# VectorE takes the first add of each unit's softmax sums, and GpSimd's adds reach one tile further

## The chip, the cores and the metric

One core of a Trainium2 chip runs the whole program. The metric is the device time of one execution in microseconds, the median of three runs. The core's engines run at the same time and are kept in order by semaphores: TensorE (PE) multiplies, VectorE (DVE), ScalarE (ACT) and GpSimd (POOL) work elementwise, SyncE (SP) issues the transfers.

## The reference

A transformer block over 8 sequences of 1024 rows with 512 columns, in float32: attention with 16 heads of 32, a residual and a layer norm, a gated feed-forward stage with weights and activations quantised to a 4-bit grid, again a residual and a layer norm.

```python
result = embeddings @ w_qkv
scores = jnp.einsum('bnqd,bnkd->bnqk', q, k) / jnp.sqrt(jnp.float32(h))
probs = jax.nn.softmax(scores, axis=-1)
ctx = jnp.einsum('bnqk,bnkd->bnqd', probs, v)
...
x = _layernorm(x + _L0_attn_ref(x, L0_attn_w_qkv), axis=-1)
x = _layernorm(x + _L0_ffn_ref(x, L0_ffn_w_gate, L0_ffn_w_up, L0_ffn_w_down), axis=-1)
```

The change touches the denominator of the softmax alone: for each query and head, the sum of the exponentials over all 1024 keys.

## The kernel before

A first phase quantises and turns the weights. Then a loop of two passes takes four sequences (batches) in each pass: eight batches in all, each with an attention stage of eight units and a feed-forward stage of eight tiles of rows.

A unit is one group of four heads and one half (512) of the queries. It has eight steps, one for each tile of 128 keys. In a step TensorE makes four blocks of scores (L1531, one for each head, 128 keys by 512 queries), ScalarE takes their exponentials into the tile's buffer (L1265, 128 x 4 x 512 f32), and TensorE multiplies them with the values into one accumulator (L1546, four narrow f32 matmuls, 32 columns of weights each). There are three buffers for exponentials (`BUFS = 3`), so tile t+3 is written where tile t stood; one of them and some sums lie in the tensor `wd`, two in `arena`.

Softmax needs each query's largest score first. TensorE makes those scores for the next unit ahead of time (L698, 32 blocks of 128 x 512 a unit, counted here from 0 to 31) and VectorE reduces each to its maximum (L604). They go through a ring of four PSUM buffers R, which projections of later groups (L678, L688), turned tiles of x (L668) and the sums share. `MAX_STEPS = (5, 5, 5, 5, 5, 4, 3, 0)` gives the number of blocks for each step: step 2 holds the numbers 10 to 14.

The sum of the exponentials is made in two ways. GpSimd adds the first tiles into an accumulator `acc`, in two halves of two heads each (L1150, two adds of 128x1024 f32 a tile): tile 1 onto tile 0, then tiles 2 to 6 (in a batch's last unit to 4), as `POOL_SUMS` says. Accumulators alternate: `x1` and `spill` in even units, parts of `wd` in odd ones (the profile calls `x1` by the name `x`). TensorE then sums over the keys with matmuls by a matrix of ones (L710): one block of four narrow f32 matmuls for `acc` and one block for each tile that GpSimd left out. This "sum" job of unit u stands in step 2 of unit u+1, after that step's second maximum (number 11) and ahead of two tiles of values. The sum of a batch's last unit comes after its steps.

The order on every engine is written out by hand: `unit_jobs` gives each step six places with their jobs, and each engine's `units` walks through them. An engine takes its instructions in this order and waits at the first one whose semaphore isn't there. Three waits are touched. The sum waits for GpSimd's last add of the unit (`pool_sum`). An exponential of tile t+3 waits until tile t has been read by GpSimd or, for tiles that GpSimd leaves out, by the sum. GpSimd's first add of a unit waits until the accumulator is free, which is after the sum of the unit before last.

Of the kernel before, what the change touches and what calls it, by code (L numbers as in the profile page):

```python
# [32 lines left out]
ALU = mybir.AluOpType  # L33
# [6 lines left out]
TILES = S // P  # L40
# [46 lines left out]
QUARTERS = 4  # L87
POOL_SUMS = [TILES - 2] * (UNITS - 1) + [TILES // 2]
MAX_STEPS = (5, 5, 5, 5, 5, 4, 3, 0)
# [158 lines left out]
def post_ln_block(nc, x_in, w_qkv, w_gate, w_up, w_down, out):  # L248
    ctx = ExitStack()
    with ctx:  # L250
# [173 lines left out]
        exp_done = sem("exp_done")  # L424
        pv_done = sem("pv_done")
        pool_sum = sem("pool_sum")
        ctxT_done = sem("ctxT_done")
# [39 lines left out]
        def sums_done(u, t, i):  # L467

            return 2 * (sum(pool_sums(v) for v in range(u)) + t - 1) + i + 1

# [567 lines left out]
        with nc.Fori(0, B // BATCHES) as n_loop:  # L1038
            with nc.Block() as block:
# [79 lines left out]
                def _(pool):  # L1119
# [17 lines left out]
                    def sum_probs(u, t, i):  # L1137
                        s, hs = TILES * u + t, slice(2 * i, 2 * i + 2)
                        pool.wait_ge(exp_done, GROUP * s + 2 * i + 2)
                        if t == 1:  # L1140
                            if u >= 2:
                                pool.wait_ge(ring_full, ring.full(("sum", u - 2, 0)))
                            if u >= UNITS and u % UNITS == 0:
                                for par in range(2):
                                    pool.wait_ge(stored[par], 16 * TILES // 2 * (u // UNITS))
                            first = probs_of(s - 1)[:, hs, :]
                        else:
                            pool.wait_ge(pool_sum, sums_done(u, t - 1, i))
                            first = acc[u % 2][i]
                        nc.gpsimd.tensor_tensor(acc[u % 2][i], first, probs_of(s)[:, hs, :], ALU.add).then_inc(pool_sum, 1)  # L1150

# [27 lines left out]
                    def units(b):  # L1179
                        for u in range(UNITS * b, UNITS * (b + 1)):  # L1180
                            first, ends = u == UNITS * b, u == UNITS * (b + 1) - 1
                            for t in range(1, pool_sums(u) + 1):
                                if ends and t == pool_sums(u):
                                    inverse_deviation("x", TILES * b)
                                for i in range(2):
                                    sum_probs(u, t, i)
                                if t == (ADD_TILE_LAST if ends else ADD_TILE) and not first:
                                    add(u - 1)
# [26 lines left out]
                def _(act):  # L1215
# [16 lines left out]
                    def probs_free(s, i):  # L1232
# [3 lines left out]
                        u, t = divmod(s, TILES)  # L1236
                        if t <= pool_sums(u):
                            act.wait_ge(pool_sum, sums_done(u, max(t, 1), i))
                        else:
                            act.wait_ge(ring_full, ring.full(("sum", u, 0)))  # L1240
# [110 lines left out]
                def _(dve):  # L1351
# [9 lines left out]
                    def context_out(u):  # L1361
# [4 lines left out]
                        if u >= 1:  # L1366
# [5 lines left out]
                            ALU.mult).then_inc(ctx_done, 1)  # L1372

                    def moments(name, i, src, free):

# [14 lines left out]
                    def units(b):  # L1390
                        last = UNITS * (b + 1) - 1
                        for (u, t), jobs in zip(steps_of(b), vector_steps(steps_of(b))):
                            if (u, t) == (last, LN_MOMENTS):
                                dve.wait_ge(added, last)
                                first_moments(TILES * b)
                            for kind, a, j in jobs:
                                if kind == "proj3":
                                    projected_low(a, j)
                                elif kind == "max":
                                    maximum(a, j)  # L1400
                                elif kind == "neg":
                                    maxima_transposed(a)
# [290 lines left out]
```

## Time and profile before

| | us |
|---|---|
| median of three runs | 3924.18 (3923.32 to 3925.02) |
| profiled execution | 3922.93 |
| its span on the core | 3921.3 |
| TensorE busy | 3744.5 (95%) |
| VectorE busy | 3024.0 (77%) |
| GpSimd busy | 2232.0 (57%) |
| ScalarE busy | 1709.7 (44%) |
| VectorE maxima (L604), 2080 of them | 1316.9 |

The span runs from the first to the last instruction; the profiled execution's own time has 1.6 us around it. Busy is the time in which an engine had an instruction running; matmuls are pipelined, so a row's length is longer than its distance to the next row. In the timeline a row is one instruction or a run of alike ones on one engine (xN); an idle time ahead of it stands in brackets, with what ended it. The profile shows two records for each f32 matmul, so a block of four is x8, and two blocks that read the same tensors are x16. A time in a timeline is the distance from the span's start. The rows are those of the first batch, whose units 0 to 7 begin at about 192, 221, 252, 285, 319, 352, 388 and 424 us.

### The profile page before, as it was taken

How to read it: one execution, taken by the hardware profiler on the slowest of the kernel's cores; microseconds unless marked ns; L12 is line 12 of the kernel's file. 1: busy time of each engine (PE TensorE's matmuls, PEld its weight loads, DVE VectorE, ACT ScalarE, POOL GpSimd, SP SyncE). 2: the span in 40 equal slices, each digit the busy share in tenths (PEclk: the TensorE clock that was granted, in tenths of full speed). 3: DMA queues.
4: the chain of work that ended last, by engine and by line, in shares of the span. 5: the costliest groups of instructions: out<-in, count | busy, mean ns of one | idle time of the engine just before them, and what ended most of it. 6: DMA issues, size and time to landing. Idle time of an engine off the chain costs nothing. (4 is left out here: it accounts for less than half of the span.)

```text
span 3921.3 us, 61535 instructions
## 1 busy us (share of the span) xinstructions
PE 3744.5 (95%) x22853; PEld 1727.3 (44%) x22853; DVE 3024.0 (77%) x5075; ACT 1709.7 (44%) x3085; POOL 2232.0 (57%) x1427
## 2 busy tenths in 40 slices
PE   3599999999999999999999999999999999999999
PEld 2244454344544355443544445434454334544354
DVE  9876787678876688667877678767887668866787
ACT  2166423663246532555226542366424553255522
POOL 1298624984268832787229862398425883278722
PEclk9699999999999999999999999999999999999999
DMA  5211101011011110111101110101101111010110
GB/s 169 81 36 34 55 21 37 17 43 48 25 31 32 35 47 20 43 27 35 47 20 39 31 57 20 39 17 42 49 22 33 30 37 46 20 42 25 31 52 22
DMA packets 106565, 152.53 MB, mean 39 GB/s; under 512 B 28176, under 2 KB 55568, under 8 KB 106128
## 3 DMA queue, kind: packets, MB, share of 16 engines
q1 hardware_dynamic: 106256, 148.49, 12.2%
q8 instruction: 185, 3.03, 0.3%
q14 instruction: 124, 1.02, 0.1%
HBM read 76.28 MB, written 19.66 MB: 24 GB/s over the span
## 5 line engine op out<-in xcount | busy, mean ns | idle before, releaser
L604 DVE TENSOR_REDUCE mx<-R 128x1 f32<-128x512 f32 x2080 | 1316.9, 683 | 536.1 <-PE R L698 533.1
L1265 ACT ACTIVATE arena<-SC 128x512 f32<-128x512 f32 x1360 | 755.6, 603 | 407.9 <-PE SC L1531 279.2
L1606 PE MATMUL SC<-wgu,split 128*128 128x512 f16 (+1 forms) x3456 | 714.5, 361 | 0.0
L1176 POOL TENSOR_TENSOR arena<-arena,sc_h 128x704 f32<-128x704 bf16 (+1 forms) x144 | 178.0, 1250 | 606.1 <-DVE arena L528 606.1
L1150 POOL TENSOR_TENSOR wd<-wd,arena 128x1024 f32<-128x1024 f32 x212 | 494.2, 2358 | 44.5 <-ACT arena L1265 44.5
L1606 PEld LDWEIGHTS SC<-wgu,split 128*128 128x128 f16 x3456 | 338.3, 98 | 331.4
L1265 ACT ACTIVATE wd<-SC 128x512 f32<-128x512 f32 x688 | 389.8, 603 | 211.8 <-PE SC L1531 149.1
L1307 ACT ACTIVATE arena<-SC,gain 128x512 f32<-128x512 f32 (+1 forms) x192 | 125.1, 651 | 810.2 <-PE R L1606 411.9
L678 PE MATMUL R<-xT,wqkv 128*128 128x512 bf16 x1632 | 421.5, 380 | 19.5 <-DVE xT L591 13.1
L698 PE MATMUL R<-ks_even,qs_even 96*128 96x512 bf16 x1056 | 395.0, 389 | 27.6 <-DVE mx L604 7.8
L698 PE MATMUL R<-arena 96*128 96x512 bf16 x1024 | 374.0, 382 | 13.2 <-DVE xT L591 8.2
L1531 PE MATMUL SC<-arena 98*128 98x512 bf16 x1024 | 371.0, 381 | 6.2 <-ACT wd L1265 1.7
L1531 PE MATMUL SC<-qs_even,ks_even 98*128 98x512 bf16 x1024 | 370.3, 382 | 2.9 <-DMA qs_even<-negT 2.4
L1150 POOL TENSOR_TENSOR x<-x,arena 128x1024 f32<-128x1024 f32 x106 | 250.2, 2361 | 23.3 <-ACT arena L1265 23.3
L1150 POOL TENSOR_TENSOR spill<-spill,arena 128x1024 f32<-128x1024 f32 x106 | 250.3, 2362 | 10.8 <-ACT arena L1265 10.8
L678 PEld LDWEIGHTS R<-xT,wqkv 128*128 128x128 bf16 x1632 | 157.2, 98 | 211.4 <-DVE mx L604 16.8
L1606 PE MATMUL R<-wgu,split 128*128 128x512 f16 (+1 forms) x1152 | 243.8, 361 | 0.0
L1628 PE MATMUL R<-wd,arena 128*128 128x512 bf16 x1056 | 234.4, 379 | 0.0
L1628 PE MATMUL CT<-wd,arena 128*128 128x512 bf16 x1056 | 234.4, 379 | 0.0
L1150 POOL TENSOR_TENSOR wd<-wd 128x1024 f32<-128x1024 f32 x96 | 224.6, 2360 | 11.4 <-ACT wd L1265 11.4
L1157 POOL TENSOR_SCALAR var_eps<-mv 128x1 f32<-128x1 f32 x128 | 28.0, 218 | 342.2 <-DVE mv L1380 341.5
L688 PE MATMUL R<-wqkv,xT 128*128 128x128 bf16 x3168 | 216.6, 220 | 1.9 <-DVE split L598 1.9
(138 smaller groups left out, 5496.6 us busy)
## 6 DMA issues: line engine op xcount, KB each, us to landing
x<-n_L_attn_embeddings_dram SPq DMA_DIRECT2D x136, 256.0 KB, 2.8
wd<-wd_kept SPq DMA_DIRECT2D x32, 512.0 KB, 5.4
out_dram<-x SPq DMA_DIRECT2D x64, 256.0 KB, 2.0
ks_even<-split SPq DMA_DIRECT2D x204, 64.0 KB, 2.0
qs_even<-split SPq DMA_DIRECT2D x408, 32.0 KB, 1.8
arena<-split SPq DMA_DIRECT2D x192, 64.0 KB, 2.0
arena<-split SPq DMA_DIRECT2D x384, 32.0 KB, 1.8
wd<-wd_kept SPq DMA_DIRECT2D x16, 384.0 KB, 7.2
```

What stands on the lines that cost most here:

```text
L604: nc.vector.reduce_max(mx[:, j:j + 1], ring_of(ring, job)[:, :], AX_X).then_inc(max_done, 1)
L678: last = nc.tensor.matmul(ring_of(ring, job)[:, :], wqkv[:, part_w, k, c:c + P], xT[:, part_x, k, half * BANK:(half + 1) * BANK], start=(k ...
L688: last = nc.tensor.matmul(ring_of(ring, job)[:, tt * P:(tt + 1) * P], xT[:, part_x, k, t * P:(t + 1) * P], wqkv[:, part_w, k, c:c + P], st ...
L698: last = nc.tensor.matmul(ring_of(ring, job)[:, :], qs[g % 2][0:STACK, a % 2, hl, t * P:(t + 1) * P], ks[g % 2][0:STACK, hl, half * BANK:( ...
L1150: nc.gpsimd.tensor_tensor(acc[u % 2][i], first, probs_of(s)[:, hs, :], ALU.add).then_inc(pool_sum, 1)
L1157: link(nc.gpsimd.tensor_scalar(var_eps[:, one], mv[:, k, 1:2], EPS, None, ALU.add))
L1176: nc.gpsimd.tensor_tensor(blocks_of(q_h[:, cols]), blocks_of(r_h[:, cols]), spread(sc_h[:, c], c.stop - c.start), ALU.mult).then_inc(qh_do ...
L1265: nc.scalar.activation(probs_of(s)[:, hd, :], SC[e % SLOTS][:, :], ACT.Exp, scale=SCALE).then_inc(exp_done, 1)
L1307: nc.scalar.activation(sg[:, k % 2, 0:CHUNKS[c][1]], GU[k % 2][0][:, 0:CHUNKS[c][1]], ACT.Silu, scale=un_gain).then_inc(silu_done, 1)
L1531: nc.tensor.matmul(SC[e % SLOTS][:, :], ks[g % 2][0:STACK_M, hd, t * P:(t + 1) * P], qs[g % 2][0:STACK_M, u % 2, hd, :], start=True, stop= ...
L1606: last = nc.tensor.matmul(GU[kk % 2][which][:, 0:w], xhT[i % 2][:, part_x * KH + k, :], wgu[:, part_w * KH + k, which * I + first:which * ...
L1628: last = nc.tensor.matmul(Y[i % 2], hT[i % 2][:, 2 * TILE_K * c + part_h * tiles + n, :], wd[:, part_w * KI + k, :], start=(k == 0 and m = ...
```

## The change

VectorE makes the first add of a unit: tiles 0 and 1, two halves, as its own instructions. They stand in step 2, after the second maximum of that step (number 11), that is where TensorE has the sum of the unit before. A new semaphore `first_sum` tells GpSimd's add of tile 2 and the exponentials that want the buffers of tiles 0 and 1. GpSimd adds tiles 2 to 6 in a batch's first unit, 2 to 7 in the six units after it, and 2 to 4 in the last; so the sum of units 1 to 6 has the block for `acc` alone.

```diff
-POOL_SUMS = [TILES - 2] * (UNITS - 1) + [TILES // 2]
+POOL_SUMS = [TILES - 2] + [TILES - 1] * (UNITS - 2) + [TILES // 2]
+FIRST_SUM_STEP, FIRST_SUM_MAX = 2, 2
...
-            return 2 * (sum(pool_sums(v) for v in range(u)) + t - 1) + i + 1
+            return 2 * (sum(pool_sums(v) - 1 for v in range(u)) + t - 2) + i + 1
...
                         pool.wait_ge(exp_done, GROUP * s + 2 * i + 2)
-                        if t == 1:
...
-                            first = probs_of(s - 1)[:, hs, :]
+                        if t == 2:
+                            pool.wait_ge(first_sum, 2 * u + i + 1)
                         else:
                             pool.wait_ge(pool_sum, sums_done(u, t - 1, i))
...
-                            for t in range(1, pool_sums(u) + 1):
+                            for t in range(2, pool_sums(u) + 1):
...
-                        if t <= pool_sums(u):
-                            act.wait_ge(pool_sum, sums_done(u, max(t, 1), i))
+                        if t < 2:
+                            act.wait_ge(first_sum, 2 * u + i + 1)
+                        elif t <= pool_sums(u):
+                            act.wait_ge(pool_sum, sums_done(u, t, i))
                         else:
                             act.wait_ge(ring_full, ring.full(("sum", u, 0)))
...
+                    def first_sums(u):
+
+                        s = TILES * u
+                        if u >= 2:
+                            dve.wait_ge(ring_full, ring.full(("sum", u - 2, 0)))
+                        if u >= UNITS and u % UNITS == 0:
+                            dve.wait_ge(qx_done, TILES * (u // UNITS))
+                            for par in range(2):
+                                dve.wait_ge(stored[par], 16 * TILES // 2 * (u // UNITS))
+                        for i in range(2):
+                            hs = slice(2 * i, 2 * i + 2)
+                            dve.wait_ge(exp_done, GROUP * (s + 1) + 2 * i + 2)
+                            nc.vector.tensor_tensor(acc[u % 2][i], probs_of(s)[:, hs, :], probs_of(s + 1)[:, hs, :],
+                                                    ALU.add).then_inc(first_sum, 1)
...
                                 elif kind == "max":
                                     maximum(a, j)
+                                    n_max += 1
+                                    if t == FIRST_SUM_STEP and n_max == FIRST_SUM_MAX:
+                                        first_sums(u)
```

The lines of the changed kernel are numbered a little otherwise: maxima L606 (L604 before), GpSimd's adds L1146 (L1150), the sum L712 (L710), values L1563 (L1546), scores L1548 (L1531), VectorE's new adds L1384.

VectorE, unit 4 of the first batch, from its first projection to its context rows; before:

```order
L598 TENSOR_TENSOR split<-R,split 128x512
L604 TENSOR_REDUCE mx<-R 128x1 x10
L598 TENSOR_TENSOR split<-R,split 128x512
L604 TENSOR_REDUCE mx<-R 128x1 x8
L1359 RECIPROCAL rec<-R 128x16
L604 TENSOR_REDUCE mx<-R 128x1 x4
```

and now:

```order
L600 TENSOR_TENSOR split<-R,split 128x512
L606 TENSOR_REDUCE mx<-R 128x1 x10
L600 TENSOR_TENSOR split<-R,split 128x512
L606 TENSOR_REDUCE mx<-R 128x1 x2
L1384 TENSOR_TENSOR x<-arena,wd 128x1024
L1384 TENSOR_TENSOR spill<-arena,wd 128x1024
L606 TENSOR_REDUCE mx<-R 128x1 x6
L1357 RECIPROCAL rec<-R 128x16
L606 TENSOR_REDUCE mx<-R 128x1 x4
```

The two adds stand between the maxima 11 and 12.

TensorE in the same step, from the last projection quarter ahead of the sum; before:

```order
L678 MATMUL R<-xT,wqkv 128x512 x3
L1531 MATMUL SC<-qs_even,ks_even 128x512
L698 MATMUL R<-ks_even,qs_even 128x512
L710 MATMUL R<-wd,ones 32x512 x4
L710 MATMUL R<-arena,ones 32x512 x4
L1546 MATMUL CT<-arena,v_even 32x512 x4
L1546 MATMUL CT<-wd,v_even 32x512 x4
L698 MATMUL R<-ks_even,qs_even 128x512
```

and now:

```order
L680 MATMUL R<-xT,wqkv 128x512 x3
L1548 MATMUL SC<-qs_even,ks_even 128x512
L700 MATMUL R<-ks_even,qs_even 128x512
L712 MATMUL R<-wd,ones 32x512 x4
L1563 MATMUL CT<-arena,v_even 32x512 x4
L1563 MATMUL CT<-wd,v_even 32x512 x4
L700 MATMUL R<-ks_even,qs_even 128x512
```

The block that read tile 7 from `arena` is gone.

GpSimd, unit 2 of the first batch (L1135 and L1137 add a unit's context to x); before:

```order
L1150 TENSOR_TENSOR x<-arena 128x1024
L1150 TENSOR_TENSOR spill<-arena 128x1024
L1150 TENSOR_TENSOR x<-x,wd 128x1024
L1150 TENSOR_TENSOR spill<-spill,wd 128x1024
L1150 TENSOR_TENSOR x<-x,arena 128x1024
L1150 TENSOR_TENSOR spill<-spill,arena 128x1024
L1150 TENSOR_TENSOR x<-x,arena 128x1024
L1150 TENSOR_TENSOR spill<-spill,arena 128x1024
L1135 TENSOR_TENSOR x<-x,ctx_new 128x4x128
L1150 TENSOR_TENSOR x<-x,wd 128x1024
L1150 TENSOR_TENSOR spill<-spill,wd 128x1024
```

and now:

```order
L1146 TENSOR_TENSOR x<-x,wd 128x1024
L1146 TENSOR_TENSOR spill<-spill,wd 128x1024
L1146 TENSOR_TENSOR x<-x,arena 128x1024
L1146 TENSOR_TENSOR spill<-spill,arena 128x1024
L1146 TENSOR_TENSOR x<-x,arena 128x1024
L1146 TENSOR_TENSOR spill<-spill,arena 128x1024
L1137 TENSOR_TENSOR x<-x,ctx_new 128x4x128
L1146 TENSOR_TENSOR x<-x,wd 128x1024
L1146 TENSOR_TENSOR spill<-spill,wd 128x1024
L1146 TENSOR_TENSOR x<-x,arena 128x1024
L1146 TENSOR_TENSOR spill<-spill,arena 128x1024
```

The unit's row of adds begins with tile 2 and is one pair further on throughout; a sixth pair, for tile 7, follows the last rows shown.

## Rows read from the trace of the kernel before

**Rows 1.** Page, part 1: engine, busy us, share of the span, instructions.

```profile
PE 3744.5 (95%) x22853; PEld 1727.3 (44%) x22853; DVE 3024.0 (77%) x5075; ACT 1709.7 (44%) x3085; POOL 2232.0 (57%) x1427
```

**Rows 2.** Busy time by stretch, from a sum to the next (header: columns).

```profile
core 0: us, PE busy (x) PEld busy (x) DVE busy (x) ACT busy (x) POOL busy (x), PEclk, DMA share, GB/s
203.05:229.10 26.05, 26.02 (x186) 11.04 (x183) 19.75 (x34) 17.34 (x33) 26.05 (x12) 1.00 0.17 49
261.49:293.85 32.36, 32.36 (x260) 14.99 (x259) 22.12 (x39) 19.49 (x36) 28.51 (x14) 1.00 0.10 26
293.85:328.53 34.68, 33.70 (x194) 12.58 (x193) 23.41 (x41) 20.43 (x38) 29.77 (x15) 1.00 0.10 24
328.53:362.22 33.69, 32.82 (x263) 15.60 (x262) 22.20 (x39) 20.53 (x38) 28.41 (x13) 1.00 0.12 32
362.22:398.05 35.83, 33.69 (x203) 13.57 (x202) 27.21 (x47) 21.83 (x42) 29.59 (x15) 1.00 0.12 38
```

**Rows 3.** Timeline of TensorE, unit 4, step 2: start, us, instruction.

```profile
328.53 1.07 PE L710 MATMUL R<-wd,ones 128*32 128x512 f32 x8
329.41 1.04 PE L710 MATMUL R<-arena,ones 128*32 128x512 f32 x8
330.27 1.04 PE L1546 MATMUL CT<-arena,v_even 128*32 128x512 f32 x8
```

**Rows 4.** Timeline of VectorE, unit 4: the maxima 10 to 13.

```profile
328.07 1.28 DVE L604 TENSOR_REDUCE mx<-R 128x1 f32<-128x512 f32 x2
332.53 1.29 DVE L604 TENSOR_REDUCE mx<-R 128x1 f32<-128x512 f32 x2 [3.18 <-PE R L698]
```

**Rows 5.** Timeline of VectorE and GpSimd, weight phase and unit 7.

```profile
99.90 1.22 DVE L528 TENSOR_TENSOR arena<-x,arena 128x1024 bf16<-128x1024 f32 x1
101.21 1.92 POOL L863 TENSOR_TENSOR arena<-arena 128x1024 f32<-128x1024 bf16 x1 [5.29 <-DVE arena L528]
102.44 1.77 DVE L522 TENSOR_TENSOR x<-x,spill 128x1024 f32<-128x1024 f32 x1
...
449.12 4.68 POOL L1150 TENSOR_TENSOR wd<-wd 128x1024 f32<-128x1024 f32 x2
451.96 1.89 DVE L514 TENSOR_SCALAR inv<-inv 128x32 f32<-128x32 f32 x1
```

**Rows 6.** Timeline of unit 2 (VectorE, GpSimd) and of unit 3's sum.

```profile
261.03 1.28 DVE L604 TENSOR_REDUCE mx<-R 128x1 f32<-128x512 f32 x2
...
264.73 2.36 POOL L1150 TENSOR_TENSOR x<-x,wd 128x1024 f32<-128x1024 f32 x1 [1.57 <-ACT wd L1265]
267.47 2.35 POOL L1150 TENSOR_TENSOR spill<-spill,wd 128x1024 f32<-128x1024 f32 x1 [0.39 <-ACT wd L1265]
...
287.27 2.37 POOL L1150 TENSOR_TENSOR spill<-spill,arena 128x1024 f32<-128x1024 f32 x1
...
293.85 0.62 PE L710 MATMUL R<-x,ones 128*32 128x512 f32 x2
```

**Rows 7.** Timeline of VectorE, unit 0: maxima 6 to 21.

```profile
198.42 3.68 DVE L604 TENSOR_REDUCE mx<-R 128x1 f32<-128x512 f32 x6 [0.25 <-PE R L698]
203.48 6.10 DVE L604 TENSOR_REDUCE mx<-R 128x1 f32<-128x512 f32 x10 [1.38 <-PE R L698]
```

**Rows 8.** Timeline of unit 5: maximum 12, and a later projection on TensorE.

```profile
366.22 0.69 DVE L604 TENSOR_REDUCE mx<-R 128x1 f32<-128x512 f32 x1 [2.58 <-PE R L698]
377.49 0.81 PE L678 MATMUL R<-xT,wqkv 128*128 128x512 bf16 x3 [0.60 <-DVE xT L591]
```

**Rows 9.** Timeline of unit 7's end: ScalarE, and TensorE's weight loads.

```profile
453.90 1.09 ACT L1265 ACTIVATE wd<-SC 128x512 f32<-128x512 f32 x2 [0.63 <-POOL wd L1150]
455.03 0.13 PEld L1546 LDWEIGHTS CT<-wd,arena 128*32 128x32 f32 x4 [0.39 <-ACT wd L1265]
455.38 0.13 PEld L1546 LDWEIGHTS CT<-wd,arena 128*32 128x32 f32 x4 [0.22 <-issue]
```

More of the change, by code:

```diff
@@ L425, in post_ln_block @@
         pv_done = sem("pv_done")
+        first_sum = sem("first_sum")
         pool_sum = sem("pool_sum")
@@ L1139, in sum_probs @@
                         pool.wait_ge(exp_done, GROUP * s + 2 * i + 2)
-                        if t == 1:
[L1141 to L1145, printed above, removed]
-                            first = probs_of(s - 1)[:, hs, :]
+                        if t == 2:
+                            pool.wait_ge(first_sum, 2 * u + i + 1)
                         else:
                             pool.wait_ge(pool_sum, sums_done(u, t - 1, i))
-                            first = acc[u % 2][i]
-                        nc.gpsimd.tensor_tensor(acc[u % 2][i], first, probs_of(s)[:, hs, :], ALU.add).then_inc(pool_sum, 1)
+                        nc.gpsimd.tensor_tensor(acc[u % 2][i], acc[u % 2][i], probs_of(s)[:, hs, :], ALU.add).then_inc(pool_sum, 1)
                     def inverse_deviation(name, i):
@@ L1395, in units @@
                                 first_moments(TILES * b)
+                            n_max = 0
                             for kind, a, j in jobs:
```

## The prediction

> **What bounds the kernel now.** I read the page's busy shares first, then the attention stage cut into its units, then one unit instruction by instruction on TensorE and VectorE, then GpSimd's own order of work. The shares say that TensorE is busy 95% of the span, VectorE 77%, GpSimd 57% [rows 1]. The averages hide that GpSimd works mainly in the attention units: from one sum to the next it is 32.4 to 35.8 us in the units 2 to 5, TensorE is busy for all of it but 0 to 2.1 us, and GpSimd for 28.4 to 29.8 us [rows 2]. So TensorE bounds a unit, and GpSimd is only 4 to 6 us less busy.
>
> At step 2 of a unit TensorE does the sum of the unit before and then two tiles of values: four blocks of four narrow f32 matmuls each, one block every 0.86 to 0.88 us, and between them nothing else [rows 3]. VectorE has nothing to reduce meanwhile: it waits 3.18 us after its twelfth maximum (number 11, counted from 0) [rows 4]. That wait is the cover for what the change adds. Units 1, 2, 3, 4, 6 and 7 show it alike; unit 0, which has no sum, shows 1.38 us [rows 7] and unit 5 shows 2.58 us [rows 8].
>
> **The change, part by part.** *Removed from TensorE.* For the units 1 to 6 GpSimd now also adds tile 7, so the sum is one block instead of two. That is 6 blocks in each of 8 batches, 48 blocks of 0.87 us, at most 41.8 us. It counts in full only where TensorE is what ends last in the units that follow; the sum of unit u runs in unit u+1, so the shorter steps are those of units 2 to 7.
>
> *Added to VectorE.* Two adds of 128x1024 f32 with both inputs in SBUF in every unit, 128 in all. The same shape with both inputs in SBUF takes 1.22 us where nothing disturbs it (the one at 99.90) [rows 5]. Instructions that don't wait for one another overlap a little: two maxima end 1.28 us after the first starts though one alone takes 0.69 [rows 4, 8], so they start 0.6 us apart, nearly 0.1 less than they last. I take 0.07 less for each join: the first add starts 0.07 before the maximum ends, the second 1.15 later, and the pair ends 2.31 us after maximum 11; the next maximum can start at +2.24. Bounds: 2.1 (more overlap) and 2.45 (none) with GpSimd idle, and 4.6 if one GpSimd add of 2.36 us comes between (the first rival).
>
> *Moved on GpSimd.* Its pair for tile 1 goes to VectorE and a pair for tile 7 comes at the end, so units 1 to 6 keep twelve adds, unit 0 has ten and the last unit six. Tile 2 now waits for VectorE's adds. In unit 2 it started 2.42 us after maximum 11 (264.73 against 261.03 + 1.28), held by ScalarE [rows 6]; whether it now starts when the first add ends (+1.2) or only when the second does (+2.3) depends on whether the two engines can read SBUF together. In the weight phase a two-input VectorE instruction that met a GpSimd instruction took 1.77 us instead of 1.22, and ended 1.08 after GpSimd's end at 103.13; in unit 7 a VectorE scaling of 32 columns took 1.89 us, to 453.85, just past the end of GpSimd's pair at 453.80 [rows 5]. The second add is already running when GpSimd hears of the first, so I take +2.3. GpSimd's start then hardly moves against maximum 11, and what is new is that its unit ends one pair (4.68 us) later, when TensorE's sum asks for it. Behind that waiting sum on TensorE's queue stand the values and all further maxima.
>
> *Unit 0, loses.* The cover is 1.38 us, the adds need 2.24, so VectorE is 0.86 late. From there it had ten maxima without a gap [rows 7]; four buffers, one of them held by a projection, pass that lateness to TensorE within three maxima. TensorE is busy 26.02 of the 26.05 us to the next sum [rows 2], so it isn't won back: -0.9.
>
> *Unit 1.* Its sum (of unit 0) keeps both blocks, and its wait covers the adds: 0.
>
> *Unit 2 to unit 3.* The shorter step would bring TensorE to the next sum at 293.85 - 0.87 = 292.98. GpSimd starts tile 2 at 262.31 + 2.31 = 264.62, works as long as before (264.73 to 289.64, less the 0.39 it then waited for ScalarE) and 4.68 more: 264.62 + 24.52 + 4.68 = 293.82 [rows 5, 6]. TensorE waits 0.8 us for it. Gain 0.1 instead of 0.87.
>
> *Units 3, 4 and 6.* In units 3 and 4 the next sum comes 34.68 and 33.69 us after the last one [rows 2], less 0.87 now; GpSimd needs about 32.3 (0.82 from the start of the sum to the end of maximum 11 [rows 3, 4], then 2.3, 24.5 and 4.7), so it is in time, and unit 6 is as long as unit 3. VectorE's cover shrinks to 3.18 - 0.87 = 2.31, and the adds need 2.24: the next maximum still starts when TensorE delivers it. Gain 0.87 each, 2.6.
>
> *Unit 5.* The wait was 2.58, and behind it TensorE waits for VectorE's transposed tiles, 0.60 us at 377.49 [rows 8]: VectorE is the bound here, and its next maximum moves from +2.58 to +2.24. Gain 0.34.
>
> *Unit 7.* TensorE's last values need ScalarE's last exponentials, which waited 0.63 us for GpSimd's last pair; the weights for them stood ready at 455.03, and the block ran at 455.38, so 0.35 is free before that chain binds [rows 9]. The chain starts from maximum 11 and moves by less than 0.1. Gain 0.4.
>
> The exponentials of step 2 now wait for GpSimd instead of the sum; that frees ScalarE for some 3 us, but TensorE's next scores stand behind the values anyway, so I count nothing. The feed-forward stage is untouched: nothing.
>
> Sum for a batch: -0.9 + 0 + 0.1 + 2.6 + 0.34 + 0.4 = 2.55 us, times 8 = 20 us. The profiled execution took 3922.93 us (span 3921.3 and 1.6 around it), so 3903 us. That execution is 1.25 us under the median of the runs shown, 3924.18, which changes nothing here.
>
> **The rivals.** *GpSimd slips in first (slower).* If GpSimd's first add starts before VectorE's second, the pair ends near 1.2 + 2.36 + 1.08 = 4.6 us after maximum 11. VectorE then restarts at +4.6 where it restarted at +1.38 (unit 0: 3.2 late), +3.18 (six units: 1.4 late) and +2.58 (unit 5: 2.0 late): 13.6 us a batch, about 109 us in all, 4032 us. It decides as soon as the pair takes over 3.2 us. For it: a VectorE instruction did wait out a whole GpSimd add [rows 5]. Against: VectorE's instructions stand in its queue with nothing to wait for, and GpSimd started 0.09 us after what released it (101.21 after 99.90 + 1.22) [rows 5]. Chance 0.06.
>
> *The engines don't exclude each other that way round.* No row shows GpSimd waiting for VectorE. If it starts at +1.2, unit 2's block counts in full and unit 7's chain starts 1.1 earlier: -0.9 + 5 x 0.87 + 0.34 = 3.8 a batch, 30 us, 3892 us. Chance 0.14. The Trainium skill (SBUF — State Buffer, section "Who interferes with whom") says that a VectorE instruction with two SBUF inputs contends with a GpSimd instruction that reads SBUF, and that whichever issues first keeps the other out until it ends. By that rule this rival falls away and the sum stays 3903; the 1.77 and 1.89 us above agree with it for VectorE as the one kept out.
>
> *Given back.* If the adds take the full 2.45 and GpSimd's start slips by the same 0.15 to 0.2, unit 0 loses 1.05, unit 2 loses 0.1, unit 4 keeps half, units 3 and 6 0.73 each, units 5 and 7 0.15 each: about 1.0 a batch, 8 us; with TensorE also stopped by VectorE behind the shorter cover of units 3, 4 and 6, next to nothing: 3915 to 3924, say 3917. For it: the cover left is 2.31 against 2.24, and GpSimd's work fills the unit to within a microsecond. Chance 0.16.
>
> *It doesn't do what it says.* The order of instructions shows the blocks gone and the adds in place, so this is left with the remainder, 0.04, with something that the rows don't show and that is slower.
>
> **How the numbers follow.** The forecast of 3903 gets 0.60, with its own range 3893 to 3914. This kernel's measurement tells 0.2%, 8 us, from no change. The forecast is on the faster side but for a twentieth; the second rival wholly; of "given back" two fifths. That makes 0.77 faster, 0.13 same, 0.10 slower. The range runs from 3885, a little below the second rival (all 48 blocks counted and unit 0's loss would be 3888), to 3924, the far end of "given back"; the first rival is left out.
>
> **What the next profile would show.** Right: one block of ones less in the step of units 2 to 7; the wait before maximum 12 filled by two adds of 1.22 us, a rest under 0.1 us; GpSimd's tile 2 starting with the end of the second add or drawn out to over 3 us; TensorE waiting about 0.8 us for GpSimd before the sum in unit 3 of each batch and hardly elsewhere; the unit 0 stretch 0.9 us longer; the feed-forward stretches as before. Wrong: adds of over 2 us, TensorE waiting for GpSimd in most units, or unit 0 no longer than before.

## The result, and the profile after

The changed kernel takes 3906.7 us (median of 6 runs, 3904.2 to 3911.3) against 3924.2 us for the kernel before (6 runs, 3921.6 to 3926.2): a ratio of 0.9958, 95% interval 0.9948 to 0.9968, so 17.5 us faster. 3903 was forecast. The profiled execution took 3908.83 us, 3907.0 of it span; the one of before had a span of 3921.3, so the two traces explain 14.3 us.

The page of the changed kernel, part 1 (engine, busy us and share, instructions), answers to [rows 1]:

```profile
PE 3712.1 (95%) x22469; PEld 1716.7 (44%) x22469; DVE 3166.1 (81%) x5203; ACT 1714.1 (44%) x3085; POOL 2201.4 (56%) x1395
```

TensorE has 32 us less to do, VectorE 142 us more, from 128 adds. GpSimd has lost 32 adds and 31 us. The gain in time is little more than half of what TensorE was spared.

Busy time by stretch, from a sum to the next, of the changed kernel (us, then each engine's busy time and instructions, the granted clock, the transfers' share and GB/s); the lines answer to [rows 2], and the last but one is the step of unit 6, the last that of unit 7:

```profile
263.28:295.45 32.17, 31.58 (x251) 14.86 (x251) 25.02 (x42) 20.15 (x38) 29.97 (x13) 1.00 0.10 26
295.45:329.45 34.00, 32.91 (x184) 12.44 (x184) 25.00 (x42) 19.96 (x38) 29.88 (x13) 1.00 0.10 24
329.45:361.87 32.42, 31.90 (x255) 15.35 (x254) 24.47 (x41) 20.41 (x39) 29.96 (x13) 1.00 0.12 34
361.87:396.94 35.07, 32.75 (x195) 13.31 (x194) 29.31 (x49) 21.64 (x43) 29.88 (x13) 1.00 0.13 39
396.94:433.30 36.36, 34.65 (x209) 13.05 (x208) 25.73 (x42) 20.16 (x38) 30.00 (x13) 0.95 0.17 45
433.30:456.30 23.00, 21.38 (x159) 8.49 (x162) 20.91 (x35) 13.89 (x26) 17.16 (x10) 1.00 0.01 1
```

The steps of units 6 and 7 before the change:

```profile
398.05:433.00 34.95, 33.87 (x217) 13.15 (x216) 23.45 (x40) 20.05 (x37) 28.82 (x14) 1.00 0.18 46
433.00:456.23 23.23, 22.24 (x167) 8.76 (x170) 18.68 (x33) 14.37 (x27) 18.70 (x12) 1.00 0.01 1
```

Against [rows 2] the stretches from units 2, 3, 4 and 5 are 0.19, 0.68, 1.27 and 0.76 us shorter. The one from unit 6 is longer, 36.36 against 34.95 us, and the granted clock is 0.95 there.

The adds themselves came out as drawn up. Timeline of VectorE and GpSimd in unit 2 of the changed kernel (start, us, instruction, idle time before it), answers to [rows 6]:

```profile
262.79 1.28 DVE L606 TENSOR_REDUCE mx<-R 128x1 f32<-128x512 f32 x2
263.99 1.22 DVE L1384 TENSOR_TENSOR x<-arena 128x1024 f32<-128x1024 f32 x1
265.12 1.23 DVE L1384 TENSOR_TENSOR spill<-arena 128x1024 f32<-128x1024 f32 x1
266.43 1.29 DVE L606 TENSOR_REDUCE mx<-R 128x1 f32<-128x512 f32 x2
...
265.35 3.21 POOL L1146 TENSOR_TENSOR x<-x,wd 128x1024 f32<-128x1024 f32 x1 [2.21 <-DVE x L1384]
268.52 2.34 POOL L1146 TENSOR_TENSOR spill<-spill,wd 128x1024 f32<-128x1024 f32 x1
```

Two adds of 1.22, starting 1.13 apart; the pair ends 2.28 us after maximum 11 (266.35 against 264.07; 2.31 was forecast), and maximum 12 starts 0.08 later. GpSimd's first add of tile 2 begins 0.14 after the first add has ended, lasts 3.21 instead of 2.36 and ends 2.21 after VectorE's second: it waited that one out. In seven of the eight units, in every batch, this add takes 3.2 us; in unit 1 it starts only when both of VectorE's are done.

### The profile page after: what moved, and what is told of

It reads as the page before. It is cut to its first block and busy times, and to the rows that moved or that the text cites. A ratio compares the mean times of both kernels' runs of the same rounds, so it can differ in the third digit from the quotient of the medians.

```text
span 3907.0 us, 60891 instructions
## 1 busy us (share of the span) xinstructions
PE 3712.1 (95%) x22469; PEld 1716.7 (44%) x22469; DVE 3166.1 (81%) x5203; ACT 1714.1 (44%) x3085; POOL 2201.4 (56%) x1395
## 5 line engine op out<-in xcount | busy, mean ns | idle before, releaser
L606 DVE TENSOR_REDUCE mx<-R 128x1 f32<-128x512 f32 x2080 | 1316.5, 683 | 372.8 <-PE R L700 367.9
L1146 POOL TENSOR_TENSOR wd<-wd,arena 128x1024 f32<-128x1024 f32 x224 | 535.0, 2414 | 86.5 <-DVE wd L1384 86.5
L700 PE MATMUL R<-ks_even,qs_even 96*128 96x512 bf16 x1056 | 396.1, 390 | 41.8 <-DVE mx L606 16.8
L1146 POOL TENSOR_TENSOR x<-x,arena 128x1024 f32<-128x1024 f32 x122 | 306.3, 2511 | 127.9 <-DVE x L1384 127.9
L1548 PE MATMUL SC<-arena 98*128 98x512 bf16 x1024 | 371.4, 381 | 5.3 <-ACT arena L1263 1.7
L1548 PE MATMUL SC<-qs_even,ks_even 98*128 98x512 bf16 x1024 | 371.2, 383 | 2.4 <-DMA qs_even<-negT 1.7
L1146 POOL TENSOR_TENSOR spill<-spill,arena 128x1024 f32<-128x1024 f32 x122 | 287.8, 2359 | 3.8 <-ACT arena L1263 3.1
L1146 POOL TENSOR_TENSOR wd<-wd 128x1024 f32<-128x1024 f32 x112 | 268.3, 2414 | 37.6 <-DVE wd L1384 37.6
L680 PEld LDWEIGHTS R<-xT,wqkv 128*128 128x128 bf16 x1632 | 157.3, 98 | 211.5 <-DVE mx L606 16.8
L700 PEld LDWEIGHTS R<-ks_even,qs_even 96*128 96x128 bf16 x1056 | 103.6, 98 | 267.9 <-DVE mx L606 109.3
```

What stands on the lines that cost most here:

```text
L606: nc.vector.reduce_max(mx[:, j:j + 1], ring_of(ring, job)[:, :], AX_X).then_inc(max_done, 1)
L680: last = nc.tensor.matmul(ring_of(ring, job)[:, :], wqkv[:, part_w, k, c:c + P], xT[:, part_x, k, half * BANK:(half + 1) * BANK], start=(k ...
L700: last = nc.tensor.matmul(ring_of(ring, job)[:, :], qs[g % 2][0:STACK, a % 2, hl, t * P:(t + 1) * P], ks[g % 2][0:STACK, hl, half * BANK:( ...
L1146: nc.gpsimd.tensor_tensor(acc[u % 2][i], acc[u % 2][i], probs_of(s)[:, hs, :], ALU.add).then_inc(pool_sum, 1)
L1548: nc.tensor.matmul(SC[e % SLOTS][:, :], ks[g % 2][0:STACK_M, hd, t * P:(t + 1) * P], qs[g % 2][0:STACK_M, u % 2, hd, :], start=True, stop= ...
```

## What each step gave, by the trace

All eight batches of the two profiled executions, cut at the first block of ones of each sum and subtracted (us won; the prediction's terms times 8). The parts add up to the 14.3.

| step | predicted | measured | what the trace of the changed kernel shows there |
|---|---|---|---|
| unit 0, with the feed-forward stage ahead of it | -7.2 | -6.8 | 237.66 against 236.90 in most batches; 1.8 of it in the first, together with the weight phase |
| unit 1 to 2 | 0 | 0.3 | |
| unit 2 to 3 | 0.8 | 1.5 | TensorE waits 0.60 for GpSimd before the sum in unit 3, in every batch |
| unit 3 | 7.0 | 5.0 | 33.85 in two batches (0.83 won); in six a transfer comes late, and it is 34.00 to 34.21 |
| unit 4 | 7.0 | 7.7 | 32.42 in seven batches; before, two batches had also waited for a transfer |
| unit 5 | 2.7 | 6.9 | 0.67 a batch and more |
| unit 6 | 7.0 | -0.6 | 34.6 to 36.9 us |
| unit 7 | 3.2 | 0.4 | 23.00 against 23.23, once 24.48 |

Unit 5 came out 4.2 us better than predicted, unit 6 7.6 and unit 7 2.8 us worse; most of unit 3's 2 us are a late transfer. *Unit 5*: VectorE's next maxima, to set against [rows 8]:

```profile
361.42 1.88 DVE L606 TENSOR_REDUCE mx<-R 128x1 f32<-128x512 f32 x3
363.21 2.35 DVE L1384 TENSOR_TENSOR wd<-arena 128x1024 f32<-128x1024 f32 x2
365.48 1.29 DVE L606 TENSOR_REDUCE mx<-R 128x1 f32<-128x512 f32 x2
```

From the end of maximum 11 (363.30) to maximum 12 it is 2.18 us, where it was 2.58, which wins 0.40. Maximum 13, which now follows without a gap and overlaps its predecessor (a pair of 1.29 instead of two of 0.69), waited another 0.18 us before:

```profile
367.10 0.69 DVE L604 TENSOR_REDUCE mx<-R 128x1 f32<-128x512 f32 x1 [0.18 <-PE R L698]
```

That makes 0.67 in all.

*Unit 7*: VectorE's moments (means and variances of the layer norm that follows) wait for GpSimd's context add, and the maxima stand behind them. First VectorE, then TensorE, changed kernel and then before:

```profile
446.92 0.69 DVE L1390 BATCH_NORM_STATS2 stats<-x 128x6 f32<-128x512 f32 x1 [0.82 <-POOL x L1137]
448.46 0.39 PE L700 MATMUL R<-ks_even,qs_even 96*128 96x512 bf16 x1 [1.49 <-DVE mx L606]
```

```profile
446.84 0.69 DVE L1377 BATCH_NORM_STATS2 stats<-x 128x6 f32<-128x512 f32 x1 [0.19 <-POOL x L1135]
448.38 0.39 PE L698 MATMUL R<-ks_even,qs_even 96*128 96x512 bf16 x1 [0.85 <-DVE mx L604]
```

The prediction looked at ScalarE's last exponentials, which still wait 0.63 for GpSimd as in [rows 9]; a shorter chain from GpSimd's context add takes 0.64 of the 0.87 first.

*Unit 6*: at the start of unit 7 TensorE's first maximum for the next batch needs the q stack (that batch's queries, copied into place by 12 transfers that SP issues one after the other). Timeline of SP and TensorE there, changed kernel, and then SP's same issues before:

```profile
412.80 8.10 SPq L549 DMA_DIRECT2D qs_even<-split  x12
422.32 0.38 PE L700 MATMUL R<-ks_even,qs_even 96*128 96x512 bf16 x1 [1.01 <-DMA qs_even<-split]
...
423.55 1.93 PE L1563 MATMUL CT<-wd,arena 128*32 128x512 f32 x8
425.26 1.82 PE L1563 MATMUL CT<-arena 128*32 128x512 f32 x8
```

```profile
414.76 7.47 SPq L547 DMA_DIRECT2D qs_even<-split  x12
```

All waits of that kind (TensorE's line and what it waited for: us in total, times, longest), changed kernel and then before:

```profile
PE R L700 <- DMA qs_even<-split: 8.8, 8, 1.5
```

```profile
PE R L698 <- DMA qs_even<-split: 4.4, 8, 1.2
```

The shorter step brought the first of these issues forward as much as TensorE itself: 15.85 us after unit 5's sum in every batch, where it had been 16.70. But the 12 issues took 7.47 us in six batches before, and in all eight of the changed kernel one of them was a long one, so that they took 8.0 to 8.7. TensorE waits 0.86 to 1.52 us where it waited 0.33 to 0.40 (before, the two batches with a long issue had 1.09 and 1.22). And behind that wait two rows of values take 1.93 and 1.82 us where such a row takes 1.04 [rows 3]: the granted clock is half, 1.2 GHz, for 3.4 us, as the row of that window says (the third figure from its end):

```profile
423.40:426.80 3.40, 3.40 (x17) 0.59 (x16) 0.72 (x2) 0.00 (x0) 3.40 (x2) 0.50 0.21 57
```

That happened in four batches of the changed kernel at this place, in two before. One such fall costs some 1.7 us: of two batches with nearly the same wait, the stretch is 36.36 with it and 34.66 without.

## The experiments

The kernel before was timed beside each; its medians there are 3923.3 (e1 to e4), 3924.0 (e5 to e8) and 3924.6 us (e9 to e11).

**The two halves apart.** e1 takes VectorE's adds without GpSimd's reach to tile 7, e2 the reach without the adds:

```diff
 # e1
-POOL_SUMS = [TILES - 2] + [TILES - 1] * (UNITS - 2) + [TILES // 2]
+POOL_SUMS = (6, 6, 6, 6, 6, 6, 6, 4)
 # e2
+VECTOR_FIRST = (0, 0, 0, 0, 0, 0, 0, 0)
...
-                            for t in range(2, pool_sums(u) + 1):
+                            for t in range(pool_from(u), pool_sums(u) + 1):
...
-                                    if t == FIRST_SUM_STEP and n_max == FIRST_SUM_MAX:
+                                    if t == FIRST_SUM_STEP and n_max == FIRST_SUM_MAX and VECTOR_FIRST[u % UNITS]:
```

> VectorE adds the first two tiles in every unit as in the changed kernel, GpSimd stops where it stopped before (tile 6, in the last unit tile 4), so every sum keeps its two blocks. Theory (the adds lie in VectorE's wait before maximum 12 except in unit 0): unit 0 is longer by 0.8 us in each of 8 batches, unit 5 gains up to 0.3, nothing else moves: 3924.2 + 6.4 - 0 to 2.7, so 3928 to 3931 us. Rival (the two adds cost TensorE something in the other units too, which would explain that units 2 and 6 gave less than a block): 0.3 us in some 5 units of each batch more, 3940 us or above. Second rival (the adds come at no cost and the longer unit 0 has another cause): 3924.

> GpSimd adds all its tiles from tile 1 on, without VectorE, and goes on to tile 7 in the units 1 to 6: the blocks of ones are gone, VectorE adds nothing. Theory (GpSimd becomes the bound of a unit): it was busy 28.4 to 29.8 us from sum to sum and gets 4.7 more, 33.1 to 34.5, against steps of 32.2 to 35.1 us that TensorE needs in the changed kernel; units 2 and 4 lose about 1.3 us each, unit 0 wins its 0.8 back: 1.9 us a batch above the changed kernel, about 3922 us (3912 to 3930), with TensorE waiting for GpSimd at most sums. Rival (GpSimd had the time anyway, the adds on VectorE buy nothing): 3907 - 6 = 3900 us and no such waits.

e1: 3927.6 us, ratio 1.0014 (1.0005 to 1.0023): 4.3 us slower, 0.4 under the theory's range. The stretch with unit 0 is 0.8 longer there, the others are in most batches as before to 0.1 us (unit 5 gained nothing, 35.75). By the traces unit 0 lost 7.4 us, and 3.3 came back in unit 6, where the clock didn't fall in this execution and did twice before. So the adds cost nothing but in unit 0. e2: 3922.7 us, ratio 0.9997 (0.9988 to 1.0006): the theory's number. GpSimd stands in the way, though not at most sums as I had expected: TensorE waits for it at the sum in unit 3 of every batch and in unit 5 of four, 20.2 us where the changed kernel has 4.8. TensorE's waits at the sums in e2, and then one of the sums:

```profile
PE R L721 <- POOL spill L1163: 20.2, 12, 2.1
```

```profile
296.14 1.07 PE L721 MATMUL R<-x,ones 128*32 128x512 f32 x2 [2.14 <-POOL spill L1163]
```

Neither half gains by itself (+4.3 and -0.6 us), both together 16.6 to 17.5: what the adds buy is the time in which GpSimd reaches tile 7. (The clock also fell nine times in e2's attention units, against five in the changed kernel.)

**Unit 0.** e3 leaves unit 0's first adds to GpSimd (the other lines as in e2).

```diff
+VECTOR_FIRST = (0, 1, 1, 1, 1, 1, 1, 1)
```

> As the changed kernel, but in unit 0 of each batch GpSimd adds the first two tiles as before the change; VectorE does it in units 1 to 7. Theory (unit 0 loses because the adds there are longer than the wait that covers them): the stretch with unit 0 is 0.8 us shorter in each of 8 batches, 3906.7 - 6.2 = 3900.5 us (3898 to 3903). Rival (that stretch is longer for another reason, such as a transfer that comes later): 3906 to 3908. Second rival (GpSimd, with two adds more in unit 0, comes late to unit 1 and 2): over 3908.

3898.9 us, ratio 0.9942 (0.9929 to 0.9956), 7.8 us under the changed kernel. The stretch of unit 0 is back at 236.88. VectorE in unit 0, e3, and then the changed kernel, both to be set against [rows 7]:

```profile
203.84 6.09 DVE L615 TENSOR_REDUCE mx<-R 128x1 f32<-128x512 f32 x10 [1.38 <-PE R L709]
```

```profile
203.01 1.22 DVE L1384 TENSOR_TENSOR x<-wd,arena 128x1024 f32<-128x1024 f32 x1
204.14 1.22 DVE L1384 TENSOR_TENSOR spill<-wd,arena 128x1024 f32<-128x1024 f32 x1
205.27 6.07 DVE L606 TENSOR_REDUCE mx<-R 128x1 f32<-128x512 f32 x10
```

The wait of 1.38 is filled, and the ten maxima start late by what the adds take beyond it. That step is shown by the stretch, not by the total: e3's five times are 3896.9, 3898.4, 3898.9, 3907.3 and 3908.7, and the last is the profiled one. There unit 0 won its 6.4 us against the changed kernel, but the clock fell three times in unit 7 instead of once, and one batch lost 3.6 us in unit 4 to a late transfer and a fall behind it. The price of unit 0 in the total is better read from e8 against e6, below.

**One block back.** e4 gives the sum in unit 7 its second block again, e5 the sum in unit 6.

```diff
 # e4
+POOL_SUMS = (6, 7, 7, 7, 7, 7, 6, 4)
 # e5
+POOL_SUMS = (6, 7, 7, 7, 7, 6, 7, 4)
```

> As the changed kernel, but GpSimd stops at tile 6 in unit 6, so the sum in unit 7 has two blocks again. The prediction counted 0.87 us a batch for that block: without it 3906.7 + 7.0 = 3913.7 us. Theory after the trace (TensorE waited longer for the transfer of the next group's q stack at unit 7's first maximum, 0.9 to 1.1 us instead of 0.3 to 0.4, and after that wait its granted clock fell to 1.2 GHz for a few us in five batches instead of two): with the block back that wait is short again and three of the five drops, 1.7 us each, are gone: 3906.7 + 2 - 5, so 3902 to 3908 us.

> As the changed kernel, but GpSimd stops at tile 6 in unit 5, so the sum in unit 6 has two blocks again. The prediction counted 0.87 us a batch for that block: 3906.7 + 7.0 = 3913.7 us. Theory after the traces (that block only brings TensorE sooner to the first maximum that needs the q stack of the next group, where it then waits for the transfer): the wait falls from 0.9 to 1.5 us to about 0.3, so the stretch costs 0.2 to 0.3 us a batch more, and the falls of the granted clock behind that wait (four there in the profiled run, 1.7 us each) go: 3906.7 + 2 - 0 to 7, so 3902 to 3909 us.

e4: 3906.6 us, within the range, but that theory put the block in the wrong place: unit 6's sum is taken in unit 7, behind the transfer. What e4 does show is unit 7's term: the stretch is 23.22 with the block and 23.00 without, TensorE's wait for the maxima 0.85 instead of 1.48 and that of VectorE's moments 0.18 instead of 0.82, so that block was worth 0.2 us a batch, not 0.4. And by chance it shows unit 6's: in six batches the 12 issues had a long one again (waits of 0.88 to 1.27 us), in two they had none. One of these two, SP and TensorE in e4:

```profile
1803.70 7.47 SPq L549 DMA_DIRECT2D qs_even<-split  x12
...
1812.56 0.38 PE L700 MATMUL R<-ks_even,qs_even 96*128 96x512 bf16 x1 [0.34 <-DMA qs_even<-split]
```

The wait is 0.34, and the stretch of unit 6 is 34.05 us there and 34.03 in the other: the full 0.87 below the 34.9 of before.

e5: 3913.0 us, ratio 0.9971 (0.9959 to 0.9982). My theory's range ended at 3909; it has fallen, and the prediction's own term (3913.7) holds: in the three batches of e5 in which no issue was long the wait is 0.34 to 0.38 and the stretch 34.90 to 34.94, 0.87 above e4's two. It is these batches that show the term, not the total: over all eight, by the traces, unit 6 is only 1.3 us longer than in the changed kernel, and unit 7, where the clock fell three times instead of once, is 3.4 longer. So the block doesn't merely bring TensorE to the wait sooner, since the transfer comes forward with it. The long issues and the falls of the clock did not go with the block either (two falls in unit 6 and three in unit 7 of e5).

**The transfer brought forward.** In e6 and e7 (e7 is the same edit on the kernel before) the projections that the q stack needs are made one step sooner; e8 is e6 with unit 0 as in e3.

```diff
-        ((4, (1, 2, 3)), (0, 2, 2, 2, 2, 2, 2, 0)), ((4, (4,)), (1, 1, 1, 1, 0, 0, 0, 0)))
+        ((4, (1, 2, 3)), (0, 3, 3, 2, 2, 2, 0, 0)), ((4, (4,)), (1, 1, 1, 1, 0, 0, 0, 0)))
```

> As the changed kernel, but in unit 6 TensorE makes the next group's projections earlier: 0, 3, 3, 2, 2, 2, 0, 0 quarters in the eight steps instead of 0, 2, 2, 2, 2, 2, 2, 0, so the half that the q stack waits for is done one step (some 4 us) sooner. Theory (TensorE's wait for the transfer of the q stack at unit 7's first maximum, 8.8 us in the eight batches, and the four falls of the granted clock behind it take what unit 6 should have gained): 3906.7 - 8.8 - 0 to 7, so 3891 to 3899 us, with no such wait in the trace. Rival (the transfer is late for another reason, such as its own 12 issues at 0.62 us or what stands ahead of it on the queue, or the quarters moved cost TensorE as much elsewhere): 3904 to 3910.

> The kernel before the change with the projections of unit 6 made earlier, 0, 3, 3, 2, 2, 2, 0, 0 quarters in its steps. Theory: before the change the wait for the q stack was 4.4 us in all eight batches with two falls of the clock behind it, so less comes back: 3923.3 - 4.4 - 0 to 3.5, 3915 to 3919 us; then the change on top of the earlier projections is worth 20 to 25 us, as the prediction's sum had it, where it is worth 16.6 to 17.5 as it stands. Rival (the earlier projections gain the same with and without the change): the difference to the run with both stays at 17.

> Both edits on the changed kernel: GpSimd adds the first two tiles in unit 0, and the projections of unit 6 are made earlier. Theory (two separate losses, in the stretch of unit 0 and at the boundary of units 6 and 7): they add up, the value of the run with earlier projections less 6.2 to 7.8 us, about 3885 to 3892 us. Rival (what one gives the other takes, as the rest of the pipeline sets the pace): no lower than the better of the two alone, 3898.

e6: 3891.0 us, ratio 0.9917 (0.9904 to 0.9931). SP's issues, and then the waits of TensorE that grew, in e6:

```profile
408.01 7.50 SPq L549 DMA_DIRECT2D qs_even<-split  x12
```

```profile
PE R L712 <- POOL spill L1146: 9.0, 16, 0.6
PE R L700 <- DVE split L600: 9.0, 22, 0.5
```

The q stack is under way 11.34 us after unit 5's sum instead of 15.85, its wait is gone, and there is no fall of the clock in any attention unit. 15.7 us came back by the medians, 18.5 by the two profiled executions; the changed kernel had waited 8.8 us for this transfer, and five falls of 1.7 (four here, one in unit 7) make another 8.5. But something else is late next, and unit 6 still gains nothing by the change (33.68 us in e6, 33.38 in e7): TensorE now meets GpSimd at the sum in unit 7 too (16 waits of 0.5 to 0.6 instead of 8) and waits 0.40 for VectorE's projection parts. Unit 7 has the gain instead, 22.40 against 23.23.

e7: 3912.2 us, ratio 0.9970 (0.9959 to 0.9981), 3 us below what I expected: besides the wait for the transfer, TensorE's waits for ScalarE and VectorE in that stretch shrank, by 0.24 us a batch. So with the transfer out of the way the change is worth 3912.2 - 3891.0 = 21.2 us, near the prediction's sum of 20; the rival that had the edit gain alike on both stays 4 us short. Part by part it is not that sum. By the traces of e7 and e6 unit 0 loses 4.0 us (7.2 were forecast; 0.76 in most batches, but the first gains 1.2), units 2 to 5 win 21.1 (17.5) and units 6 and 7 together 4.6 (10.2). e8: 3884.9 us, ratio 0.9901 (0.9886 to 0.9916); 6.1 less than e6, so unit 0's loss and that of the transfer add up.

**The adds one maximum sooner.** e9 is e8 with

```diff
-FIRST_SUM_STEP, FIRST_SUM_MAX = 2, 2
+FIRST_SUM_STEP, FIRST_SUM_MAX = 2, 1
```

> The kernel with GpSimd's first adds in unit 0 and the earlier projections, and VectorE's two adds one maximum earlier, after maximum 10 of a unit instead of 11. Theory (GpSimd stood idle for 2.2 us before the second add let it start, and its late end makes TensorE wait 0.5 to 0.7 us at the sums in units 3 and 7, 9.1 us in that kernel; VectorE's work before maximum 12 is the same in sum): GpSimd starts and ends 0.6 us sooner, these waits fall to 0 to 1 us, maximum 12 starts when it did: 3884.9 - 8 to 9, 3875 to 3879 us. Rival (the buffer of maximum 11, released 2.3 us later, holds TensorE up before the sum or maximum 13): 0.3 to 0.9 us in seven units of each batch, 3895 to 3930 us.

3882.9 us, ratio 0.9895 (0.9880 to 0.9911): the lowest median of all, but 2.0 us were won and not 8 to 9, and the times of e8 and e9 overlap. GpSimd in unit 2, e9:

```profile
264.23 3.20 POOL L1163 TENSOR_TENSOR x<-x,wd 128x1024 f32<-128x1024 f32 x1 [1.62 <-DVE x L1401]
267.87 2.35 POOL L1163 TENSOR_TENSOR spill<-spill,wd 128x1024 f32<-128x1024 f32 x1 [0.44 <-ACT wd L1280]
```

GpSimd was ready for the second add 0.44 us before it could start: that add needs tile 2's last exponentials, whose scores stand behind the values on TensorE's queue. In the changed kernel they were ready only 0.2 us before GpSimd asked for them (268.33 against 268.52), so there was nothing more to win; TensorE's waits at the sums only fell from 9.1 to 8.1 us. No buffer held TensorE up.

**The rival made to happen.** In e10 VectorE's two adds stand on either side of maximum 12, so that GpSimd can start between them.

```diff
-                                    if t == FIRST_SUM_STEP and n_max == FIRST_SUM_MAX:
-                                        first_sums(u)
+                                    if t == FIRST_SUM_STEP and n_max in (FIRST_SUM_MAX, FIRST_SUM_MAX + 1):
+                                        first_sums(u, (n_max - FIRST_SUM_MAX,))
```

> As the changed kernel, but VectorE makes its first add after maximum 11 and its second after maximum 12. GpSimd's first add can then start when the first is done, while VectorE is at a maximum that reads PSUM, and VectorE's second add meets it. Theory (the two engines' two-input instructions keep each other out, the rival 'GpSimd slips in first' made to happen): GpSimd's first add takes 2.4 us instead of 3.2, VectorE's second add waits for its end and shows 1.6 to 1.9 us instead of 1.22, maximum 13 starts 1.5 us later than it did, and TensorE loses 0.8 to 1.5 us in seven units and about 2 in unit 0 of each batch: 3965 to 4005 us. Rival (they don't exclude each other this way round): the second add takes 1.22 us beside GpSimd's, maximum 13 is 1.0 us late, half of which the short waits behind it take up: 3930 to 3950 us.

4028.5 us, ratio 1.0272 (1.0258 to 1.0286). GpSimd and VectorE in unit 2, e10:

```profile
271.22 2.36 POOL L1146 TENSOR_TENSOR x<-x,wd 128x1024 f32<-128x1024 f32 x1 [2.91 <-DVE x L1384]
272.88 1.78 DVE L1384 TENSOR_TENSOR spill<-arena 128x1024 f32<-128x1024 f32 x1
274.59 0.68 DVE L606 TENSOR_REDUCE mx<-R 128x1 f32<-128x512 f32 x1
274.81 2.35 POOL L1146 TENSOR_TENSOR spill<-spill,wd 128x1024 f32<-128x1024 f32 x1 [1.23 <-DVE spill L1384]
```

Now GpSimd's add is the undisturbed one, 2.36 us, and VectorE's second add ends 1.08 us after GpSimd's end at 273.58, having shown 1.78 us: the exclusion as the theory had it. The price was higher than I expected. Of the 122 us against the changed kernel, 45 are TensorE's longer waits for the maxima at one line alone (16.8 us, 21 times, in the changed kernel); waits for them at two more lines, and for the turned tiles (8.1 us in the changed kernel), make 31 more:

```profile
PE R L700 <- DVE mx L606: 62.0, 110, 1.9
PE R L680 <- DVE mx L606: 8.9, 8, 1.1
PE R L722 <- DVE mx L606: 8.3, 40, 0.2
PE R L700 <- DVE xT L593: 22.3, 16, 2.3
```

What I hadn't counted is the clock, which fell 23 times in the attention units, in every batch, where it fell five times in the changed kernel: some 30 us at 1.7 each. The other 15 us or so I have not traced. That the time comes close to what the prediction put on this rival (4032) is chance: the prediction had no fall of the clock in it, and both adds ahead of maximum 12.

The Trainium skill (SBUF — State Buffer, section "Who interferes with whom") has the rule that whichever of the two engines issues first keeps the other out until it is done. The traces agree both ways round: 3.2 instead of 2.36 us for GpSimd behind VectorE in the changed kernel, 1.78 instead of 1.22 for VectorE behind GpSimd in e10. Of the two rows that the prediction set beside the rule, the one of 1.77 us is such a case; the scaling of 1.89 us reads one tensor, not two.

**The wait and the clock.** e11 makes the projections later instead.

```diff
-        ((4, (1, 2, 3)), (0, 2, 2, 2, 2, 2, 2, 0)), ((4, (4,)), (1, 1, 1, 1, 0, 0, 0, 0)))
+        ((4, (1, 2, 3)), (0, 1, 2, 2, 2, 2, 2, 1)), ((4, (4,)), (1, 1, 1, 1, 0, 0, 0, 0)))
```

> As the changed kernel, but unit 6 makes the next group's projections later: 0, 1, 2, 2, 2, 2, 2, 1 quarters in its steps, so the q stack's half is done one step later. Theory (TensorE's wait for the q stack ends when the transfer does, and its granted clock falls to 1.2 GHz for some us behind a wait of about 1 us or more): the wait at unit 7's first maximum grows from 1 to about 4 or 5 us in every batch, and the clock falls behind it in all eight batches instead of four: 3906.7 + 8 x 3.5 to 4.2 + 4 x 1.7, about 3941 to 3947 us. Rival (the falls of the clock have nothing to do with the wait): the wait grows as said, but the number of falls there stays between 2 and 5, and the time is 3934 to 3940.

3923.0 us, ratio 0.9996 (0.9986 to 1.0005), below both. TensorE's wait there, e11:

```profile
PE R L700 <- DMA qs_even<-split: 17.6, 8, 2.4
```

The edit moved the transfer by 1.7 us, not by a step of 4, so the wait grew to 1.95 to 2.43 us. It stood in every batch, and the clock fell behind it in three (this execution, 3919.1 us, is the fastest of ten). That refutes my theory that a wait of 1 us or more brings the fall by itself. Over the profiled runs of all kernels but e10, this stretch had 50 waits of 0 to 0.64 us (32 of them none at all) and no fall, and 46 waits of 0.77 to 2.43 us with 24 falls: none without the wait, about every second time with it, and a longer one not more often. What decides in the single case stays open.

## Why the prediction came out near

*Right, and shown by a run or row:* the price of the adds (2.28 against 2.31) and their cover (e1); unit 0's loss (0.76 against 0.9, e3); GpSimd's start held until the second add ends (changed kernel); GpSimd the one that is late at unit 3's sum (0.60 against 0.8), and more so and in unit 5 too without VectorE's help (e2); units 3 and 4, with 0.83 and 0.86 a batch where no transfer was late; the feed-forward stage untouched but for unit 0's shift.

*Wrong:* the step "unit 6 is as long as unit 3", so that it gains 0.87. That holds where SP's 12 issues for the q stack take their 7.47 us (e4's two batches against e5's three). In the changed kernel they never did: the prediction read the sum, VectorE's cover and GpSimd there, but not the transfer at the end of the step for which TensorE already waited 0.33 to 0.40 us, so that whatever lengthens the issues is paid in full, 0.5 to 1.2 us a batch, and half the time a fall of the clock of 1.7 us behind it. *Mis-sized:* unit 5 (0.34 forecast, 0.67 measured; the gap of 0.18 ahead of maximum 13 was not counted) and unit 7 (0.4 forecast, 0.23 measured; the chain that binds is GpSimd's context add, VectorE's moments and the maxima behind them, which e4 shows). "Hardly elsewhere" holds for TensorE's waits for GpSimd, but TensorE's waits for VectorE's maxima grew from 7.8 to 16.8 us in the trace, in unit 0 (0.5) and unit 7 (0.6).

That the total was met to 4 us is in part luck: unit 5's surplus makes up for more than half of unit 6's miss. So is the nearer match without the late transfer (e6 against e7: 21.2 for 20): units 6 and 7 give less than half of their forecast there, as GpSimd and VectorE are late next, and unit 5 and a smaller loss in unit 0 fill the gap.

## What to carry to other kernels

Before counting a shorter step in full, look in the trace for a wait that is already there at its end, however short: a transfer for which the bounding engine waits 0.3 us has no slack left, and a delay in its issues takes the gain. Starting it one step sooner removed that wait (e6), and the next two, for GpSimd and VectorE, came into view: look for those as well. Two edits of which neither gains alone can gain together when one pays for the time of the other, so test them apart and together. And put an engine's two-input work in one piece where the other engine is waiting: the two adds cost 4 us back to back (e1), and splitting them 122 more (e10).

## What was not expected of the hardware

Some of SP's issues take 0.8 to 2.1 us instead of 0.59. For each of the 50 such issues in the trace of before (from 200 us on) an instruction fetch began between 0.6 us ahead of it and 0.5 us before its end; of the 1457 issues of the usual length 53 have one. In the changed kernel it is 42 of 43 against 49 of 1464. One of them, changed kernel, SP's issue and then the transfers from 415.8 to 416.6 us (queue and kind: packets, MB, share):

```profile
416.51 1.22 SPq L549 DMA_DIRECT2D qs_even<-split  x1
```

```profile
q8 instruction: 1, 0.02, 7.4%
```

A long issue makes the chain of 12 some 0.3 to 1.2 us longer, and where the long ones fall differs from kernel to kernel: among the q stack's 12 issues in two batches before, in eight of the changed kernel, in six of e4 and in five of e5. That the fetch is the cause is argued from this coincidence; no run took it away, and why it sits where it does is open.
